# Engine programs directly behind the first barrier, without a block around them

### Which function is being tuned?

```python
support = x @ weight                                    # 4096x256 @ 256x256
y = x + (1.0 - t[0]) * support + t[0] * (adj @ support)  # adj: 4096x4096
m, v = mean(y, axis=-1), var(y, axis=-1)
out = (y - m) / sqrt(v + 1e-5)
```

### What does the change do?

The block is no longer opened. The five bodies become functions with names, and are called one after the other, each with its engine. No instruction inside a body is edited, and the waits of SyncE on the stores at the end of its body stay. What the block added is gone: the bodies' own places in the program, and the barrier behind them.

```diff
-        block = ctx.enter_context(nc.Block())
...
-        @block.sync
-        def _(sp):
+        def load_and_store(sp):
...
-        @block.scalar
-        def _(act):
+        def scalar_engine(act):
...
-        @block.gpsimd
-        def _(pool):
+        def pool_engine(pool):
...
-        @block.vector
-        def _(dve):
+        def vector_engine(dve):
...
-        @block.tensor
-        def _(pe):
+        def tensor_engine(pe):
...
             project_last()
 
+        load_and_store(nc.sync)
+        scalar_engine(nc.scalar)
+        pool_engine(nc.gpsimd)
+        vector_engine(nc.vector)
+        tensor_engine(nc.tensor)
```

### Where does the old version spend its time?

One profiled execution on the slowest core, in us unless ns is written; L12 is line 12 of the kernel. 1 busy time (PEld: TensorE's weight loads), 2 busy tenths in 40 slices (PEclk: granted clock), 3 DMA queues, 4 the chain that ended last, 5 costly groups with the idle time before them and its releaser, 6 DMA issues.

```text
span 382.8 us, 4178 instructions
## 1 busy us (share of the span) xinstructions
PE 376.0 (98%) x1686; PEld 309.9 (81%) x1686; DVE 238.5 (62%) x335; ACT 145.7 (38%) x114; POOL 22.4 (6%) x19
## 2 busy tenths in 40 slices
PE   8999999999999999999999999999999999999994
PEld 5788888888888888888888888888888888888883
DVE  4958965446879467744577346873377643697315
ACT  4757544233352433323424324244332334523002
POOL 1201400003000010000100001000100001000000
PEclk9999999999999999999999999999999999999998
DMA  8999996556465756556655565756647567321001
GB/s 253 415 410 417 415 422 260 193 206 219 174 234 200 262 193 250 181 218 263 220 193 206 205 232 212 252 188 217 223 164 274 181 260 274 123 98 55 2 0 56
DMA packets 19107, 84.42 MB, mean 221 GB/s; under 512 B 1936, under 2 KB 6800, under 8 KB 11408
## 3 DMA queue, kind: packets, MB, share of 16 engines
q1 hardware_dynamic: 18656, 83.89, 59.6%
q10 hardware_dynamic: 432, 0.26, 0.2%
HBM read 79.95 MB, written 4.19 MB: 220 GB/s over the span
## 4 chain that ended last, share of the span: by engine, by line
PE 97%; DMA 1%; DVE 1%; ACT 0%; SPq 0%; issue 0%; DVEq 0%
PE agg L568 30%; PE agg L570 30%; PE agg L569 30%; PE out_ps L631 3%; PE out_ps L632 2%; DMA a_raw<-in_first_run 1%; PE agg L580 0%; PE agg L584 0%; PE agg L588 0%; ACT x_raw L329 0%; DVE x_raw L535 0%; DVE stats L539 0%; ACT a_hi L261 0%; PE out_ps L652 0%; PE out_ps L654 0%
## 5 line engine op out<-in xcount | busy, mean ns | idle before, releaser
L365 DVE TENSOR_TENSOR a_lo<-a_raw,a_hi 128x2048 fp32r<-128x2048 f32 x60 | 138.1, 2303 | 111.2 <-ACT a_hi L267 111.2
L568 PE MATMUL agg<-a_hi,x_hi 128*128 128x512 f32 x504 | 196.4, 390 | 0.0
L570 PE MATMUL agg<-a_hi,x_lo 128*128 128x512 f32 x504 | 196.2, 389 | 0.0
L569 PE MATMUL agg<-a_lo,x_hi 128*128 128x512 f32 x504 | 196.1, 389 | 0.0
L267 ACT ACTIVATE a_hi<-a_raw 128x2048 fp32r<-128x2048 f32 x60 | 114.7, 1913 | 128.9 <-PE agg L570 121.0
L568 PEld LDWEIGHTS agg<-a_hi,x_hi 128*128 128x128 f32 x504 | 94.6, 188 | 20.1 <-issue 0.3
L570 PEld LDWEIGHTS agg<-a_hi,x_lo 128*128 128x128 f32 x504 | 94.6, 188 | 19.9
L569 PEld LDWEIGHTS agg<-a_lo,x_hi 128*128 128x128 f32 x504 | 94.6, 188 | 19.4
L345 POOL TENSOR_TENSOR xt<-xt,omt_col 128x1024 f32<-128x1024 f32 x8 | 17.9, 2240 | 292.4 <-DMA xt<-in_xT 292.4
L631 PE MATMUL out_ps<-w_split,z_hi 128*128 128x512 f32 x56 | 20.0, 397 | 0.0
L278 ACT ACTIVATE std<-var_eps 128x4 f32<-128x4 f32 x7 | 1.4, 206 | 47.7 <-DVE var_eps L406 47.7
(11 more groups left out here) (76 smaller groups left out, 93.9 us busy)
## 6 DMA issues: line engine op xcount, KB each, us to landing
a_raw<-in_adjT SPq DMA_DIRECT2D x60, 1024.0 KB, 4.9
xt<-in_xT SPq DMA_DIRECT2D x8, 512.0 KB, 6.0
rows<-in_x SPq DMA_DIRECT2D x8, 512.0 KB, 5.7
out<-x_raw SPq DMA_DIRECT2D x7, 512.0 KB, 2.9
x_raw<-in_first_run SPq DMA_DIRECT2D x6, 512.0 KB, 12.3
a_raw<-in_first_run SPq DMA_DIRECT2D x8, 256.0 KB, 4.4
a_raw<-in_first_run SPq DMA_DIRECT2D x4, 512.0 KB, 7.2
x_raw<-in_first_run SPq DMA_DIRECT2D x4, 128.0 KB, 4.0
```

What stands on the lines that cost most here:

```text
L365: nc.vector.tensor_tensor(a_lo[:, slot], a_raw[:, slot], a_hi[:, slot].bitcast(f32), ALU.subtract).then_inc(a_lo_ready[slot], 1)
L568: nc.tensor.matmul(bank, x_hi[:, j, cols], a_hi[:, slot, b], start=first, stop=False)
L569: nc.tensor.matmul(bank, x_hi[:, j, cols], a_lo[:, slot, b], start=False, stop=False)
L570: return nc.tensor.matmul(bank, x_lo[:, j, cols], a_hi[:, slot, b], start=False, stop=last)
```

### How fast was the old version?

| | before |
|---|---|
| runs, median (lowest to highest) | 384.52 us (384.37 to 384.85) |
| profiled execution, time | 384.54 us |
| profiled execution, span | 382.8 us |
| granted TensorE clock, mean | 0.995 |
| TensorE matmul busy | 376.0 us (98%) |
| VectorE busy | 238.5 us (62%) |
| ScalarE busy | 145.7 us (38%) |
| GpSimd busy | 22.4 us (6%) |

### What did the forecast say?

The prediction took TensorE's matmuls, 97% of the chain, as the bound. A gain of 0.35 us at the end and at most 0.02 us at the start, together about 0.4 us, gave 384.1 us, range 383.6 to 384.6.

### What happened to the run time?

The kernel needs nearly the same time, 0.29% less.

| | before | after |
|---|---|---|
| runs, median (lowest to highest) | 384.76 us (383.85 to 384.97), 9 runs | 383.39 us (383.02 to 383.89), 9 runs |
| ratio of the times | | 0.9971, 95% interval 0.9963 to 0.998 |
| profiled execution, time | 384.54 us | 383.85 us |
| profiled execution, span | 382.8 us | 382.6 us |
| time less span, profiled execution | 1.74 us | 1.25 us |

The kernel became faster by 0.29%, with an interval of 0.2% to 0.37%. The rows on the span and on the time less the span matter most: of the 0.69 us between the two profiled executions only 0.2 us lie inside the span.

What follows compares the result with a forecast made beforehand.

Steps and rivals of the forecast that it cites:

- That only the ends of the run can move: Whole kernel: 97% of the chain is TensorE's matmuls, which the change leaves alone, so only start and end can shorten.
- The start: SyncE before its first load at 0.80 us: dropping the jump into its body gains at most 0.02 us.
- way to a slower run: Early pieces: newly laid out code makes an engine wait once, 1 us, for its instructions; about 385.1 us, chance 0.05.
- The end of the span: Behind the last store's landing, about 0.5 us: the barrier's 0.2 us and perhaps half of the remaining 0.3 go, 0.35 us.
- The upper bound: Both ends of the span together: at most 0.5 + 0.07 = 0.57 us, 0.15% of the time, can be gained.
- the way to a larger gain: Outside the profiled span: part of the 1.7 us by which time exceeds span shortens; gain over 0.2% (0.77 us), chance 0.18.
- The time and the chances: Whole run: 384.1 us; chances 0.18 for faster by over 0.2%, 0.77 for within 0.2%, 0.05 for slower by over 0.2%.

### Why was the prediction right on the way and short in size?

**The main cause.** The barrier behind the block kept all five programs from ending until the last store had landed, and a program's end costs time that the profile does not show. Without the barrier TensorE, VectorE, ScalarE and GpSimd end while SyncE still waits for the stores, and only SyncE's own end stays on the path. The number: the time exceeded the span by 1.74 us before and by 1.24 us after; with the change kept and only a wait on the stores put at the end of the other four programs, it was 1.76 us again, and with that wait on GpSimd alone 1.78 us. The mean gain over all runs is 384.37 - 383.47 = 0.90 us: 0.50 us from this, and 0.41 us (with a standard error of 0.12) from the span, at whose end the traces show 0.4 us gone.

**That only the ends of the run can move.** Right for what the change does. The matmuls' order and their 97% or 98% share of the chain stayed. The early matmuls moved too, but they also do so between profiles of one and the same kernel.

**The start.** The prediction put the jump into SyncE's body at no more than 0.02 us, from the gap of 0.07 us before the first load. That nothing moved is right: the first load goes out at 0.80 us before and at 0.81 us after, and the first matmul at 0.84 us in both. But the traces show no jump there, only SyncE's at the end, so the price was right by luck: what a jump at the start would cost is not shown. Nor would so little have reached the end. In a second profile of the kernel before, and in those of all changed kernels, the chain begins with the ten matmuls on constants and not with the loads. The prediction's way to a slower run, an engine that waits once for its own instructions in the early pieces, is not seen either; its 1 us was no measured figure.

**The end of the span.** The prediction counted 0.5 us behind the last landing, and took 0.35 us of them as gain. Right, and slightly low: from the start of the last stores to the end of the span it is 3.3 us before and 2.9 us after, a gain of 0.4 us, about 0.2 us each for SyncE's jump and for the barrier. With one barrier put back and no jumps, its part was 0.2 us. The Trainium skill, in "Runtime: NRT & Kernel Launch", section "Instruction fetch mechanics", says that a taken branch to a target outside the engine's window of code stalls on a fetch. The 0.2 us of SyncE's jump are no such stall: in the trace of the kernel before no transfer of instructions is recorded from 381 us on.

**The upper bound.** This step failed. The prediction said that no more than 0.57 us could be gained, and took the 1.7 us by which the time exceeds the span as fixed; it named their shrinking only as the way to a larger gain. They are not fixed: they hold the end of the program that ends last, and 0.50 us of them went. The trace of the kernel before already had the hint, in rows that the prediction did not show. Every engine's last instruction stood at 382.7 or 382.8 us at the barrier, though GpSimd's drain had started at 321.7 us and TensorE's at 376.0 us. A barrier that moves four engines' ends past the stores was priced by its own 0.2 us, not by what it holds back. The Trainium skill, in "Runtime: NRT & Kernel Launch", section "The ~15µs preamble/postamble breakdown", lists behind the kernel a wait for all engines and a reset of semaphores on each of them. No trace here shows these steps. The runs agree with a wait for all engines: the last end decides, and holding GpSimd alone cost as much as holding all four.

**The time and the chances.** Forecast were 384.1 us and 0.77 for a change within 0.2%; measured were 383.39 us, below the range of 383.6 to 384.6, and a ratio of 0.9971. The direction was right; the gain was 1.37 us by the medians of the first nine runs each and 0.90 us by the means over all runs, against 0.4 us forecast. The 1.37 us are more than the causes found. The kernel before has spans from 382.0 to 383.4 us among its 61 runs, so nine runs leave a few tenths to chance. The 0.90 us, or 0.23%, are the better figure for the change: they lie inside the interval and are what the two causes add up to, 0.50 us beyond the span and 0.4 us at its end.

**What stays open.** What GpSimd does in the 0.5 us behind its program is in no trace. The change's jump at SyncE's end, put back alone, cost 0.1 us at the end of the span and 0.09 us behind it; that the latter is the rest of the same jump fits the 0.2 us before, but was not tried. The scatter of the spans lies at the start in the traces: in seven of eight profiles the time from the second group of products to the last stores is the same within 0.03 us, while the start of that group varies from 6.37 to 7.26 us. That the same holds for the runs without a trace, and why the early matmuls become quick at different moments, is not shown.

### What carries over to other kernels?

Let only the engine that must wait for the last store do so, and let every other program run out as soon as its work is done: here a barrier at the end cost its own 0.2 us and then the longest end among the engines that it held. Compare time less span between two kernels, run by run: here it scattered by about 0.1 us where the spans scattered by more than 1 us, and it separated the causes when the medians did not. For gains of 0.2% on a kernel of this length, nine runs are few.

### What did the runs show of the hardware that was not expected?

The end of a program cost differently on each of the three engines that were tried. Measured against SyncE's, TensorE's is 0.27 us longer (1.51 against 1.24 us beyond the span) and GpSimd's 0.54 us (1.78 against 1.24 us), and what decides is the longest, not the sum: four engines held together gave 1.76 us.

In the first 7 us the matmuls follow each other every 0.43 us at first and every 0.23 us later, and the moment of the change differs between profiles of one and the same kernel. In seven of eight profiles this accounts for the whole difference in the start of the last stores, up to 0.87 us (378.99 to 379.86 us).
